# One-hots of an edge matrix: two strips per VectorE comparison on paired 16-bit keys, and the turned copies shared between two engines

## What was changed

The numbers compared become bf16. Keys and places are kept twice side by side, so that both inputs and the output of a two-tensor comparison have an innermost contiguous pair. One such comparison makes the `hot_a` of two strips (10 windows, each row widened from 125 to 126) and one their `hot_key`; GpSimd makes none. The ring holds three pairs of strips instead of four strips. Of the four copies of turned blocks of a tile VectorE now makes the second and fourth and ScalarE the first and third, with a semaphore for each of the two PSUM banks.

```diff
--- before.py
+++ after.py
@@ -215,7 +215,7 @@
         sb = lambda name, shape, dtype=F32: p.sb("ek_" + name, shape, dtype, scope)
         sem = lambda name, recycled=True: p.sem("ek_" + name, recycled)
 
-        self.keys, self.places = sb("keys", [128, WINDOWS]), sb("places", [128, WINDOWS])
+        self.keys, self.places = sb("keys", [128, WINDOWS, 2], BF16), sb("places", [128, WINDOWS, 2], BF16)
         self.limit_i, self.limit, self.base = sb("limit_i", [P, G], I32), sb("limit", [P, G]), sb("base", [P, G])
         self.blocks, self.block, self.block_i = sb("blocks", [P, G]), sb("block", [P, G]), sb("block_i", [P, G], I32)
         self.inside, self.start, self.start_i = sb("inside", [P, G]), sb("start", [P, G]), sb("start_i", [P, G], I32)
@@ -330,8 +330,8 @@
     def vector_keep(self, dve, ready):
         nc = self.nc
         dve.wait_ge(self.keys_turned, 1)
-        nc.vector.tensor_copy(self.places[:], self.places_turned)
-        nc.vector.tensor_copy(self.keys[:], self.keys_turned_bank).then_inc(ready, 1)
+        nc.vector.tensor_copy(self.places[:], self.places_turned.unsqueeze(2).broadcast_to([128, WINDOWS, 2]))
+        nc.vector.tensor_copy(self.keys[:], self.keys_turned_bank.unsqueeze(2).broadcast_to([128, WINDOWS, 2])).then_inc(ready, 1)
 
     def vector_last(self, dve):
         nc, chain = self.nc, self.chain
@@ -366,10 +366,9 @@
 
 
     nc = p.nc
-    BATCHES, RING = 4, 4
+    BATCHES, RING, JOINED = 4, 3, 2
+    HOTS, EVEN_P = JOINED * PER_STRIP, P + P % 2
     NORMS = ((0, 2), (2, CHUNKS))
-    BY_POOL = ((1,), (1, 3))
-    pool_hots = lambda w_: w_ // 2 * 3 + w_ % 2
     BATCH = TILES // BATCHES
     with ExitStack() as scope:
         sb = lambda n, shape, dtype=F32: p.sb(f"nm_{n}", shape, dtype, scope)
@@ -378,11 +377,11 @@
         w_mean = sb("w_mean", [128, KB, 2 * HEADS0])
         inverse_size = sb("inverse_size", [HALF, 2])
         w = sb("w", [128, KB, 2 * HALF])
-        order = sb("order", [128, P], I16)
-        key_order = sb("key_order", [128, TILES, WINDOW], I16)
+        order_i, order = sb("order_i", [128, EVEN_P], I16), sb("order", [128, EVEN_P], BF16)
+        key_order_i, key_order = sb("key_order_i", [128, TILES, WINDOW], I16), sb("key_order", [128, KEYS], BF16)
         ident = sb("ident", [P, P], F16)
-        hot_a = sb("hot_a", [128, RING, PER_STRIP, P], BF16)
-        hot_key = sb("hot_key", [128, RING, PER_STRIP, KEYS], BF16)
+        hot_a = sb("hot_a", [128, RING, HOTS, EVEN_P], BF16)
+        hot_key = sb("hot_key", [128, RING, HOTS, KEYS], BF16)
         adj_T = sb("adj_T", [P, 2, TILES, P], F16)
         mean, var, half, std = (sb(n, [P, TILES]) for n in ("mean", "var", "half", "std"))
         banks = p.ps("nm_banks", [128, 8, 512], scope=scope)
@@ -396,9 +395,9 @@
         kv_loaded = sem("kv_loaded")
         w_loaded, sized, w_turned, w_kept = sem("w_loaded"), sem("sized"), sem("w_turned"), sem("w_kept")
         projected_ready, high_ready, low_ready = sem("projected_ready"), sem("high_ready"), sem("low_ready")
-        made, hot_ready, hot_used = sem("made"), sem("hot_ready"), sem("hot_used")
-        pool_hot_ready, keys_ready = sem("pool_hot_ready"), sem("keys_ready")
-        window_kept, turn_ready, turn_kept = sem("window_kept"), sem("turn_ready"), sem("turn_kept")
+        made, ordered, hot_ready, hot_used = sem("made"), sem("ordered"), sem("hot_ready"), sem("hot_used")
+        keys_ready = sem("keys_ready")
+        window_kept, turn_ready, turn_kept = sem("window_kept"), sem("turn_ready"), [sem("even_turn_kept"), sem("odd_turn_kept")]
         total_ready, total_kept = sem("total_ready"), sem("total_kept")
         chain = Chain(sem("chain"))
         with nc.Block() as block:
@@ -420,32 +419,32 @@
             def _(pool):
                 made_first.pool(pool)
                 ek.pool_first(pool)
-                nc.gpsimd.iota(order[:], [[1, P]], base=0, channel_multiplier=0)
-                nc.gpsimd.iota(key_order[:], [[1, TILES], [TILES, WINDOW]], base=0, channel_multiplier=0).then_inc(made, 1)
+                nc.gpsimd.iota(order_i[:], [[1, EVEN_P]], base=0, channel_multiplier=0)
+                nc.gpsimd.iota(key_order_i[:], [[1, TILES], [TILES, WINDOW]], base=0, channel_multiplier=0).then_inc(made, 1)
                 ek.pool(pool)
                 pool.wait_ge(normed, TILES)
                 nc.gpsimd.memset(parts[:, :, :, HALF:HALF + 1], 1.0).then_inc(made, 1)
-                pool.wait_ge(keys_ready, 1)
-                for w_ in range(STRIPS):
-                    if w_ >= RING:
-                        pool.wait_ge(hot_used, w_ - RING + 1)
-                    for s in BY_POOL[w_ % 2]:
-                        n = w_ * PER_STRIP + s
-                        nc.gpsimd.tensor_scalar(hot_a[:, w_ % RING, s, :], order[:], ek.places[:, n:n + 1], None,
-                                                ALU.is_equal).then_inc(pool_hot_ready, 1)
 
             @block.vector
             def _(dve):
-                def build(w_):
-                    if w_ >= RING:
-                        dve.wait_ge(hot_used, w_ - RING + 1)
-                    for s in range(PER_STRIP):
-                        n = w_ * PER_STRIP + s
-                        if s not in BY_POOL[w_ % 2]:
-                            nc.vector.tensor_scalar(hot_a[:, w_ % RING, s, :], order[:], ek.places[:, n:n + 1], None, ALU.is_equal)
-                        last = nc.vector.tensor_scalar(hot_key[:, w_ % RING, s, :], key_order[:].rearrange("p b d -> p (b d)"),
-                                                       ek.keys[:, n:n + 1], None, ALU.is_equal)
+                def build(i):
+                    if i >= RING:
+                        dve.wait_ge(hot_used, (i - RING + 1) * JOINED)
+                    at = slice(i * HOTS, (i + 1) * HOTS)
+                    for hot, numbers, found in ((hot_a, order, ek.places), (hot_key, key_order, ek.keys)):
+                        half_row = hot.shape[-1] // 2
+                        every = [128, HOTS, half_row, 2]
+                        last = nc.vector.tensor_tensor(hot[:, i % RING].rearrange("p n (m two) -> p n m two", two=2),
+                                                       numbers[:].rearrange("p (m two) -> p m two", two=2).unsqueeze(1).broadcast_to(every),
+                                                       found[:, at, :].unsqueeze(2).broadcast_to(every), ALU.is_equal)
                     last.then_inc(hot_ready, 1)
+
+                def keep_turned(t, j):
+                    n = t * BATCHES + j
+                    dve.wait_ge(turn_ready, n + 1)
+                    nc.vector.tensor_copy(adj[:P, t, j * BATCH * P:(j + 1) * BATCH * P].rearrange("p (b a) -> p b a", b=BATCH),
+                                          turned[:, n % 2, 0:BATCH * 128].rearrange("p (b a) -> p b a", b=BATCH)[:, :, 0:P]
+                                          ).then_inc(turn_kept[n % 2], 1)
 
                 def keep_low(t):
                     dve.wait_ge(high_ready, t + 1)
@@ -521,20 +520,29 @@
                         keep_low(low)
                         low += 1
                 dve.wait_ge(made, 1)
+                nc.vector.tensor_copy(order[:], order_i[:])
+                nc.vector.tensor_copy(key_order[:], key_order_i[:].rearrange("p b d -> p (b d)")).then_inc(ordered, 1)
                 ek.vector_keep(dve, keys_ready)
                 dve.wait_ge(keys_ready, 1)
+                dve.wait_ge(ordered, 1)
                 for t in range(low, TILES):
                     keep_low(t)
                     step = t - low
                     if step % 2 and step // 2 < RING:
                         build(step // 2)
-                for w_ in range(RING, STRIPS):
-                    build(w_)
-                    if w_ == PER_TILE:
+                for i in range(RING, STRIPS // JOINED):
+                    build(i)
+                    if i == RING:
                         ek.vector_last(dve)
-                    if w_ % PER_TILE == 2 and w_ >= 2 * PER_TILE:
-                        keep_total(w_ // PER_TILE - 2)
+                    for w_ in range(i * JOINED, (i + 1) * JOINED):
+                        t, j = w_ // PER_TILE - 1, w_ % PER_TILE - 2
+                        if t >= 0 and j in (1, 2):
+                            keep_turned(t, 2 * j - 1)
+                        if t >= 1 and j == 0:
+                            keep_total(t - 1)
                 keep_total(TILES - 2)
+                for j in (1, 3):
+                    keep_turned(TILES - 1, j)
                 keep_total(TILES - 1)
 
                 dve.wait_ge(kv_loaded, 32)
@@ -552,11 +560,11 @@
                 def build(w_):
                     if w_ >= 2:
                         pe.wait_ge(window_kept, w_ - 1)
-                    pe.wait_ge(hot_ready, w_ + 1)
-                    pe.wait_ge(pool_hot_ready, pool_hots(w_ + 1))
+                    i, first = w_ // JOINED, w_ % JOINED * PER_STRIP
```

(16 more changed lines are left out.)

## What the kernel has to compute

```python
def _sage(x, src, dst, W_l, b_l, W_r):
    msg_sum = jax.ops.segment_sum(x[src], dst, num_segments=N_NODES)
    cnt = jax.ops.segment_sum(jnp.ones((src.shape[0],), x.dtype), dst, num_segments=N_NODES)
    aggr = msg_sum / jnp.maximum(cnt, 1.0)[:, None]
    return aggr @ W_l.T + b_l + x @ W_r.T
h_fwd = _sage(x, src, dst, W_l_f, b_l_f, W_r_f)
h_bwd = _sage(x, dst, src, W_l_b, b_l_b, W_r_b)
...
```

## Baseline

| | |
|---|---|
| median of 3 runs | 1466.12 us |
| lowest to highest | 1465.98 to 1468.79 us |
| span of the profiled execution | 1467.1 us |
| TensorE busy | 1177.5 us, 80% |
| VectorE busy | 747.6 us, 51% |
| GpSimd busy | 600.5 us, 41% |
| ScalarE busy | 454.9 us, 31% |

### Its profile

How to read it: one execution, slowest core, us unless ns; L and a number is a source line. 1 busy time by engine, 2 the same in 40 slices (tenths; PEclk the granted TensorE clock), 3 DMA queues, 4 the chain that set the end, 5 groups by cost and what they waited for, 6 DMA issues and landing times. The chain is left out here.

```text
span 1467.1 us, 22800 instructions
## 1 busy us (share of the span) xinstructions
PE 1177.5 (80%) x7604; PEld 921.6 (63%) x7604; DVE 747.6 (51%) x2374; ACT 454.9 (31%) x916; POOL 600.5 (41%) x700
## 2 busy tenths in 40 slices
PE   3777789898428887076999999998998789975997
PEld 2677789366316665065777777776876465545886
DVE  5999961478763343643544444443445361233332
ACT  2577750432312222021333333333332234231110
POOL 3466630203415665006656666666566200002442
PEclk9899999999758999587999999999999989996999
DMA  5000000400432222654555555555555137366551
GB/s 121 1 2 2 2 2 2 112 4 1 129 138 75 84 78 60 146 172 144 170 153 169 163 168 164 171 171 170 159 175 173 38 101 229 89 162 205 171 186 53
DMA packets 97275, 165.62 MB, mean 113 GB/s; under 512 B 15505, under 2 KB 59181, under 8 KB 96773
## 3 DMA queue, kind: packets, MB, share of 16 engines
q1 hardware_dynamic: 71669, 90.69, 21.5%
q0 software_dynamic: 25488, 73.39, 16.5%
HBM read 138.40 MB, written 27.63 MB: 113 GB/s over the span
## 5 line engine op out<-in xcount | busy, mean ns | idle before, releaser
L2326 POOL DMA_INDIRECT em_gathered<-edge_table,el_which x313 | 302.7, 967 | 188.5 <-DVE em_hidden L2416 111.5
L2338 PE MATMUL em_projected<-em_w,em_attr 128*128 128x256 f32 x1252 | 295.9, 391 | 27.1 <-DVE em_hidden L2416 16.8
L2338 PEld LDWEIGHTS em_projected<-em_w,em_attr 128*128 128x128 f32 x1252 | 242.9, 196 | 72.3 <-issue 38.5
L2416 DVE TENSOR_TENSOR em_hidden<-em_projected,em_gathered 128x512 f32<-128x512 f32 (+1 forms) x157 | 107.4, 686 | 202.9 <-PE em_projected L2338 99.6
L2438 ACT ACTIVATE em_hidden<-em_hidden 128x512 f32<-128x512 f32 (+1 forms) x157 | 98.7, 629 | 262.1 <-DVE em_hidden L2416 221.6
L434 POOL TENSOR_SCALAR nm_hot_a<-nm_order,ek_places 128x125 bf16<-128x125 int16 x150 | 99.5, 671 | 52.1 <-PE nm_banks L558 49.2
L446 DVE TENSOR_SCALAR nm_hot_key<-nm_key_order,ek_keys 128x100 bf16<-128x100 int16 x500 | 118.8, 265 | 0.0
L2752 POOL DMA_INDIRECT oe_hidden<-oe_table,oo_node x27 | 26.0, 962 | 182.3 <-DMA oe_table<-state 130.9
L2838 PE MATMUL oe_banks<-oe_wd,xn_T 128*128 x432 | 99.3, 384 | 0.0
L445 DVE TENSOR_SCALAR nm_hot_a<-nm_order,ek_places 128x125 bf16<-128x125 int16 x350 | 94.9, 273 | 0.0
L2838 PEld LDWEIGHTS oe_banks<-oe_wd,xn_T 128*128 128x128 f32 x432 | 81.4, 193 | 10.3
(11 more groups left out here) (503 smaller groups left out, 2253.9 us busy)
## 6 DMA issues: line engine op xcount, KB each, us to landing
em_attr<-in_edge_attr_sets SPq DMA_DIRECT2D x156, 256.0 KB
oe_table<-state SPq DMA_DIRECT2D x20, 448.0 KB
oe_wd<-in_ffn_Wd SPq DMA_DIRECT2D x8, 1024.0 KB
em_gathered<-edge_table,el_which POOLq DMA_INDIRECT x313
mx_w<-in_ffn_w SPq DMA_DIRECT2D x16, 256.0 KB
oe_table<-state SPq DMA_DIRECT2D x1, 2248.8 KB
state<-in_x SPq DMA_DIRECT2D x5, 448.0 KB
state<-in_x SPq DMA_DIRECT2D x1, 2240.0 KB
```

What stands on the lines that cost most here:

```text
L2326: nc.gpsimd.indirect_dma_start(out=gathered[:, n % GATHERED, :], out_offset=None, in_=table, in_offset=bass.IndirectOffsetOnAxis(ap=lanes. ...
L2338: last = nc.tensor.matmul(projected[:, k % BANKS, n % 2, :], attr[:, k % ATTR_RING, (n % 2 * KB + f) * 128:(n % 2 * KB + f + 1) * 128], w1 ...
L2416: nc.vector.tensor_tensor(pair_slots(k), projected[:, k % BANKS, 0:width, :], gathered[:, at:at + width, :], ALU.add).then_inc(pre_ready, 1)
```

## On the chip

Change in run time: -2.5%.

| | before | after |
|---|---|---|
| median | 1466.05 us | 1428.42 us |
| lowest to highest | 1462.12 to 1468.79 us | 1423.5 to 1433.45 us |
| ratio to before (95% interval) | | 0.9748 (0.9723 to 0.9772) |
| profiled span | 1467.1 us | 1424.5 us |
| TensorE, VectorE busy | 1177.5, 747.6 us | 1160.2, 682.2 us |

What follows compares the result with a forecast made beforehand. VectorE was taken to bound the stage at about 60 to 204 us. 95 strips at 0.37 us give 35 us, less about 3 at the start: 1466 - 32 = 1434 us, range 1423 to 1449.

Steps and rivals of the forecast that it cites:

- The limit and the main cause: One-hot stage, about 60 to 204 us: VectorE bounds it, 8.7 instructions x 0.171 = 1.49 us per strip; each strip gives 0.37 us.
- The rate: VectorE's two joined comparisons: contiguous 16-bit pairs take half of 2.37 us per two strips, 0.6 us per strip.
- The prediction's own argument that contiguous 16-bit data can go faster: One-source comparisons of contiguous 16-bit rows on VectorE need only 8 ns more for 25 more elements, 273 against 265 ns.
- The risk that was named: VectorE's comparisons stay at one element per cycle: 1.53 us per strip instead of 1.48, about 1471 us.
- First step that missed: GpSimd: GpSimd keeps up and waits for TensorE in the one-hot stage, so taking it out costs nothing by itself.
- Second step that missed: the turned copies on VectorE: 0.4 turned copies per strip of at most 0.7 us, VectorE about 0.95 us; TensorE limits at 0.98, about 1.1 with handoffs.
- The start: The first strips, which fill the rings, give back about 3 us, an estimate.
- The sum: 95 strips at 0.37 us give 35 us, less about 3 for the first strips: 1466 - 32 = 1434 us.
- The pass over `adj`: TensorE's pass from 204 to 256 us is unchanged and later stages only move forward.

## Looking back

### Why the prediction was right, and where two of its steps missed

**The limit and the main cause.** The prediction said that VectorE bounds the stage by its 8.5 comparisons and 0.2 copies per strip at 0.171 us each, and that the joined comparisons on paired keys lift this. That is what happened: VectorE made the stage's one-hots in less time. Two strips had taken 17 comparisons on VectorE, 2.9 us at 0.171 us each, and 3 more on GpSimd; now all of them are two instructions that take 1.31 us from start to start. Per strip the stage went from 1.48 to 1.14 us, and 95 strips x 0.34 = 32 us of the 37.6 us of the medians (1466.05 to 1428.42 us). Two things bring this together: one instruction for ten windows pays the fixed time of an instruction once, and the contiguous pair lets a two-source comparison take two elements in the time of one. Each half was tried without the other in the changed kernel, in one execution each: joined, but with the key repeated by a step of 0, 1469.62 us; on pairs, but with one instruction per window, 1471.19 us. Neither shows a gain, yet both also suffer from the turned copies on VectorE. With ScalarE making all turned copies the joined comparison with a step of 0 took 1443.98 us and 1.27 us per strip, a gain of 1.0% (ratio to before 0.9899, interval 0.9870 to 0.9929), and with the pairs as well 1420.97 us and 1.09. Pairs without the joining were not run that way.

**The steps of the change, by the time of the last strip in each trace.** They depend on the order in which they are taken:

| | last strip at | step |
|---|---|---|
| kernel before | 204.7 us | |
| GpSimd's one-hots made by VectorE | 217.6 us | +12.9 |
| one comparison for two strips, step of 0 | 184.4 us | -33.2 |
| keys in contiguous pairs | 167.5 us | -16.9 |
| half the turned copies on VectorE (the whole change) | 172.3 us | +4.8 |

The step of -33.2 us holds more than the joining: the numbers also become bf16, the comparison takes two sources in place of one and a number per partition, and the ring holds three pairs of strips in place of four strips. These were not taken apart. The ring can hardly matter in this step, as VectorE was busy 20.00 of 20 us on both sides of it.

**The rate.** The prediction took half of 2.37 us for the 2260 elements of two strips, from 1.05 ns an element in comparisons of the kernel before. Measured from start to start, averaged over the stage, the two comparisons take 0.722 and 0.589 us, 1.31 us together, which is 0.51 ns an element over the 260 elements of difference. With a step of 0 they take 1.380 and 1.110 us, which is 1.04 ns. By the Trainium skill's "Vector Engine (DVE) Microarchitecture Reference", section 5.1, a two-source operation takes two elements per cycle if all tensors are 2-byte and have an innermost step of 1, and one element read again as an input goes at one; these traces agree on both. What is left over is the fixed time: 0.589 - 1000 x 0.00051 = 0.08 us on pairs and 1.110 - 1000 x 0.00104 = 0.07 us with the step of 0, and twenty single comparisons on pairs took 2.54 us where two joined ones took 1.31, 0.07 us for each instruction more. By section 5.2 of the same page of the Trainium skill, measured mostly on 32-bit data, the fixed time is about 75 ns per instruction and the plain rate about 1.04 ns an element; the traces agree on both. The 1.18 us predicted left the fixed times out, and the two comparisons took 0.13 us more than that. The prediction's own argument that contiguous 16-bit data can go faster rested on the step from 100 to 125 elements in one-source comparisons; it gave 265 and 273 ns where the rows have 266 and 274, and both hold what GpSimd added. Without GpSimd's comparisons they took 229 and 240 ns, 11 ns for 25 elements, and the argument stands.

**The risk that was named,** one element per cycle, was priced at 1471 us. The changed kernel with the key repeated by a step of 0 took 1469.62 us in one execution. That near match is partly luck. The price for the comparisons was right (1.24 us per strip against 1.19), but the waits for transposes, 0.19 us, were in no term, and the turned copy took 0.40 us from start to start, not 0.7. The strip took 1.62 us, not 1.53, and the last strip came 13.5 us later than before, yet the profiled spans were 1467.7 and 1467.1 us: the rest was made up behind the stage, which no term foresaw.

**First step that missed: GpSimd.** It was said that taking GpSimd's one-hots out costs nothing by itself. It does two things. With VectorE making all of them by the old comparison and nothing else changed the kernel took 1474.54 us (ratio 1.0084, interval 1.0059 to 1.0109), because each strip had 1.5 comparisons more. But VectorE's instructions then followed each other every 0.159 us in place of 0.171, and the comparison of 125 elements took 240 ns in place of 274. GpSimd's work beside it had cost VectorE 0.012 us an instruction, 8.7 x 0.012 = 0.10 us of each strip. Together, 1.5 x 0.159 - 0.10 = 0.14 us per strip is 13 us over 95 strips, and the last strip came 12.9 us later.

**Second step that missed: the turned copies on VectorE.** The sum gave VectorE 0.95 us per strip, 0.28 of it for the turned copies, TensorE 0.98 us as the limit, and 1.1 us with handoffs. TensorE did become the engine nearest to its limit: it was busy 97.03 us of the 108 from 64 to 172 us. VectorE's work was even less than stated, 0.655 + 0.4 x 0.40 + 0.2 x 0.2 = 0.86 us. What no term held is the order of VectorE's work: its instructions run in the order written, and a turned copy that waits for its transposes stands ahead of the next one-hots. VectorE waited 27.4 us for transposes, and TensorE in its turn 11.0 us for one-hots. With the copies back on ScalarE TensorE did not wait for one-hots at all, was busy 19.11 of 20 us, and the strip took 1.09 us; TensorE then waited 5.9 us for ScalarE's strip copies ahead of its sums, and the last strip came 4.8 us earlier. VectorE's waits by themselves are not the price: in that run it waited 34.5 us for the totals, and TensorE lost nothing by it. The same sharing of copies alone, in the kernel before, made it slower by 1.3% (1480.0 us), as 0.16 us of work more per strip on the engine that was the limit. ScalarE had room for all of them, 14.94 of 20 us busy before and 17.72 with the faster one-hots.

**The start.** A loss of 3 us was allowed for the first strips. The first one-hot matmul came 1.7 us later (59.5 in place of 57.8 us), but the sums began at 63.1 in place of 63.6 us, so nothing was lost. TensorE's clock may have had a part in it. Before, it was granted 0.50 (1.2 of 2.4 GHz) from 62 to 66 us, after TensorE had been busy only 0.76 of the 2 us from 60 to 62; with the change it stayed at 1.00. That is no firm effect of the change: with it and all turned copies on ScalarE, the clock was again 0.50 from 64 to 66 us, though TensorE had been busy 1.60 and 1.50 us in the two windows of 2 us ahead. The lines are of the kernel before (two) and of that run:

```profile
62.00:64.00 2.00, 1.40 (x14) 1.26 (x13) 1.97 (x13) 0.78 (x2) 0.95 (x3) 0.50 0.01 4
64.00:66.00 2.00, 2.00 (x22) 2.00 (x21) 2.00 (x13) 1.18 (x3) 1.55 (x3) 0.50 0.00 0
...
64.00:66.00 2.00, 2.00 (x21) 2.00 (x20) 1.26 (x2) 0.70 (x2) 0.00 (x0) 0.50 0.00 0
```

**The sum.** 35 - 3 = 32 us were predicted and the stage gave 32.6, with a slightly smaller gain per strip (0.34 in place of 0.37 us) and no loss at the start: these two differences cancel, which is luck. The pass over `adj` was rightly left unchanged (46.5 us before, 46.4 after). The medians differ by 5 us more. Of these some may be scatter: the kernel before, run again beside the experiments, had medians of 1463.93 and 1461.4 us. In the profiled pair the extra is 10 us, behind the linear attention. One two-source instruction of VectorE beside GpSimd, 6.64 us in one trace and 0.54 in the other, makes up 6 us of it at that point and 4.7 us of it 20 us later, as some comparable instructions behind it took longer with the change (0.73 in place of 0.33 us); but its length changes from kernel to kernel with nothing near it edited. Whether its length follows from the change was not tried. The distance then grows from 37.4 to 42.3 us by the time the next attention begins (748.7 and 706.4 us). In its last part, from 39.4 us on, TensorE's granted clock was 0.92 after the change (620 to 706 us) and 0.89 before (660 to 749 us). What caused this stays open.

### What to carry to other kernels

Many short comparisons on one engine are priced by their pitch (the time from one start to the next), not their length: join them into one two-source instruction, and where the repeated operand would have a step of 0, keep it twice side by side in 16 bits. Price both halves, the fixed time of each instruction and the time of each element, since one alone may bring little: here the joining alone brought 1.0% and both together 3.0%, with the turned copies on ScalarE. Be careful with moving a copy that waits for another engine onto the engine that feeds that other engine, even when the sum of its work still fits: in an engine's fixed order the wait holds up the work behind it, and it costs what the other engine then stands idle. Before leaving a helper engine at work beside the limit, compare the limit's pitch with and without it.

### What the runs showed of the hardware

- A two-source 16-bit comparison ran at 0.51 ns an element where the key is a contiguous pair that an outer step of 0 repeats, and at 1.04 ns where one element is repeated by an innermost step of 0.
- The fixed time of a two-source comparison was 0.07 to 0.08 us, with pairs and with a step of 0. On pairs 126 elements took 0.133 us from start to start, where one-source comparisons of 125 and 100 elements with one number per partition took 0.159 us on average without GpSimd's beside them and 0.171 with.
- Comparisons of GpSimd beside VectorE lengthened VectorE's from 240 to 274 ns (125 elements) and from 229 to 266 ns (100 elements).
- A turned copy of 125 x 625 16-bit elements out of PSUM took 485 ns on VectorE (0.40 us from start to start) and 694 ns on ScalarE.
- One VectorE instruction of 160 elements with two sources took 0.54 to 6.64 us beside GpSimd's tensor operations.
